# A graph layer's tail: group-wise normalising inside VectorE's last loop, a split reciprocal, scatters without a bound

## The diff under test

The blocks are multiplied by groups of four. The first `AHEAD` = 6 groups come before VectorE's loop, after a reciprocal of their columns alone; the reciprocal of the rest follows, and group `sl + 6` is multiplied at the head of turn `sl` of the loop. GpSimd waits once a group. Each empty row gets the number of a spare row behind the nodes (`NC * P` + partition), `neigh` grows by 128 rows, and the scatter has no bounds check.

```diff
-        neigh = nc.dram_tensor("neigh_dram", (NC * P, D), F32, kind="Internal").ap()
+        neigh = nc.dram_tensor("neigh_dram", ((NC + 1) * P, D), F32, kind="Internal").ap()
...
+            pool.iota(spare[:], pattern=[[0, 1]], base=NC * P, channel_multiplier=1,
+                      allow_small_or_imprecise_dtypes=True).then_inc(s_spare, 1)
...
-                pool.wait_ge(s_nb, b + 1)
+                if b % GRP == 0:
+                    pool.wait_ge(s_nb, g + 1)
                 pool.indirect_dma_start(neigh, bass.IndirectOffsetOnAxis(ap=rowi[:, b:b + 1], axis=0),
-                                        U[:, b * UW:b * UW + D], None,
-                                        bounds_check=N - 1, oob_is_err=False).then_inc(s_sca[g % 4], 16)
+                                        U[:, b * UW:b * UW + D], None).then_inc(s_sca[g % 4], 16)
...
+            FIRST = min(AHEAD * GRP, BLK)
+
+            def normalise(g):
+
+                b0, b1 = g * GRP, min(g * GRP + GRP, BLK)
+                if b0 < b1:
+                    num = ub[:, b0:b1, 0:D].rearrange("p b (h d) -> p b h d", h=HEADS)
+                    dve.tensor_tensor(num, num, rden3[:, b0:b1, :].unsqueeze(3).to_broadcast([P, b1 - b0, HEADS, HD]),
+                                      ALU.mult).then_inc(s_nb, 1)
+
+            dve.wait_ge(s_spare, 1)
...
-            dve.tensor_scalar(empty[:], ub[:, :, D], 0.0, float(4 * N), ALU.is_equal, ALU.mult).then_inc(s_n, 1)
+            dve.tensor_scalar(empty[:], ub[:, :, D], 0.0, spare[:, 0:1], ALU.is_equal, ALU.mult).then_inc(s_n, 1)
...
-            dve.reciprocal(rden[:], den[:]).then_inc(s_n, 1)
+            dve.reciprocal(rden[:, 0:FIRST * HEADS], den[:, 0:FIRST * HEADS]).then_inc(s_n, 1)
...
-            for b in range(BLK):
-                num = ub[:, b, 0:D].rearrange("p (h d) -> p h d", h=HEADS)
-                dve.tensor_tensor(num, num, rden3[:, b, :].unsqueeze(2).to_broadcast([P, HEADS, HD]),
-                                  ALU.mult).then_inc(s_nb, 1)
+            for g in range(AHEAD):
+                normalise(g)
+            if FIRST < BLK:
+                dve.reciprocal(rden[:, FIRST * HEADS:LB], den[:, FIRST * HEADS:LB]).then_inc(s_n, 1)
+                dve.wait_ge(s_n, 6)
             for sl in range(NG + 3):
+                normalise(sl + AHEAD)
                 j = sl - 3
```

More of the change, by code:

```diff
@@ L39 @@
 GRP = 4
+AHEAD = 6
 ALU = mybir.AluOpType
@@ L160, in gnn_layer @@
         rowi = sb("rowi", [P, BLK], I32)
+        spare = sb("spare", [P, 1])
         s_w = sem("s_w")
@@ L218, in gnn_layer @@
         s_usc = sem("s_usc")
+        s_spare = sem("s_spare")
         s_n = sem("s_n")
```

## What the kernel has to compute

```python
h = relu(layernorm(x))
xp = (concat([h[src], edge_attr]) @ W_proj.T + b).reshape(-1, 4, 32)
e = sum(xp * attn_vec, -1)
ex = exp(e - segment_max(e, dst)[dst])
alpha = ex / segment_sum(ex, dst)[dst]
h_neigh = segment_sum((xp * alpha[:, :, None]).reshape(-1, 128), dst)
g = relu((h_neigh + h) @ W_out.T + b_out)
out = x + layernorm(g) * gamma + beta
```

## The kernel as it stood

| | |
|---|---|
| time, median of 3 runs | 4317.66 us (4316.97 to 4332.02) |
| span of the profiled execution | 4329.8 us |
| PE / DVE / ACT / POOL busy, share of the span | 84% / 72% / 55% / 71% |
| chain that ended last, by engine | PE 46%, issue 15%, DVE 13%, DMA 10%, POOL 10% |
| scatters (L420) | 98, busy 122.0 us, mean 1245 ns |
| last accumulation ends, last instruction ends | 4141.5 us, 4327.3 us |

### Its profile

The page is one execution under the profiler, slowest core; times in us unless marked ns, Lnnn a source line. Parts: engine busy times, 40 slices in busy tenths (PEclk is TensorE's granted clock), DMA queues, the critical chain, the costliest instruction groups (busy, mean ns, idle before and its releaser), DMA issues.

```text
span 4329.8 us, 90216 instructions
## 1 busy us (share of the span) xinstructions
PE 3628.9 (84%) x21236; PEld 3160.5 (73%) x21236; DVE 3110.1 (72%) x9489; ACT 2395.0 (55%) x5081; POOL 3084.7 (71%) x3232
## 2 busy tenths in 40 slices
PE   4688888888888888888888888888888888888868
PEld 3577777777777777777777777777777777777757
DVE  6577777777777777777777777777777777777755
ACT  5355555555555555555555556555555555555534
POOL 0777777777777777777777777777777777777655
PEclk9678878877888888878887888888878788788878
DMA  5533333333333333333333333333333333333244
GB/s 134 150 80 88 77 78 86 78 78 86 77 80 85 79 87 81 83 83 78 88 79 80 87 79 87 79 88 79 82 84 79 85 79 78 87 79 85 68 117 122
DMA packets 204876, 374.56 MB, mean 87 GB/s; under 512 B 74705, under 2 KB 138850, under 8 KB 196495
## 3 DMA queue, kind: packets, MB, share of 16 engines
q0 software_dynamic: 103136, 217.81, 20.9%
q1 hardware_dynamic: 100202, 154.02, 14.9%
q10 hardware_dynamic: 1282, 0.46, 0.1%
HBM read 346.20 MB, written 25.88 MB: 86 GB/s over the span
## 4 chain that ended last, share of the span: by engine, by line
PE 46%; issue 15%; DVE 13%; DMA 10%; POOL 10%; DVEq 3%; ACT 1%; POOLq 0%; SPq 0%; ACTq 0%
PE ps L539 29%; PE ps L491 12%; POOL work L403 9%; DMA work<-table_dram,meta 9%; DVE U L861 5%; DVE ext L764 1%; DVE work L841 1%; DVEq L848 1%; DVE work L711 1%; DVEq L861 1%; DVE suf L750 1%; DVE ccomp L777 1%; DVE carry L773 1%; PE ps L525 1%; POOL neigh_dram L420 1%
## 5 line engine op out<-in xcount | busy, mean ns | idle before, releaser
L403 POOL DMA_INDIRECT work<-table_dram,meta x3125 | 2955.9, 946 | 1088.5 <-issue 917.9
L539 PE MATMUL ps<-work,selmem 128*128 128x133 f32 x12500 | 2188.3, 334 | 197.9 <-DVE U L861 98.4
L539 PEld LDWEIGHTS ps<-work,selmem 128*128 128x128 f32 x12500 | 1930.2, 233 | 337.9 <-DVE U L861 252.6
L861 DVE TENSOR_TENSOR U<-U,ps 128x266 f32 x3125 | 1327.4, 425 | 628.2 <-PE ps L539 536.5
L1045 ACT ACTIVATE selmem<-selmem 128x768 f32<-128x768 f32 x1125 | 895.3, 796 | 1302.0 <-PE ps L539 1275.8
L1039 ACT ACTIVATE selmem<-iota,ncrel 128x256 f32<-128x256 f32 x3125 | 1354.6, 493 | 1.3 <-issue 1.3
L491 PE MATMUL ps<-we,work 64*128 64x132 f32 x6250 | 1197.3, 332 | 38.0 <-DVE work L711 26.5
L491 PEld LDWEIGHTS ps<-we,work 64*128 64x128 f32 x6250 | 952.3, 222 | 224.6 <-issue 103.7
L711 DVE TENSOR_TENSOR work<-work,ps 128x396 f32<-128x396 f32 x1125 | 590.3, 525 | 190.4 <-DMA work<-table_dram,meta 186.1
L841 DVE TENSOR_TENSOR work<-work,ps 128x384 f32<-128x384 f32 x1125 | 576.3, 512 | 0.0
L525 PE MATMUL ps<-r,hot 1*128 1x4 f32 x250 | 60.9, 312 | 165.9 <-DVE r L817 163.1
(11 more groups left out here) (110 smaller groups left out, 1945.6 us busy)
## 6 DMA issues: line engine op xcount, KB each, us to landing
work<-in_ef SPq DMA_DIRECT2D x125, 800.0 KB
work<-table_dram,meta POOLq DMA_INDIRECT x3125
seg<-in_seg SPq DMA_DIRECT2D x125, 50.8 KB
neigh_dram<-U SPq DMA_DIRECT2D x1, 6272.0 KB, 25.4
U<-neigh_dram SPq DMA_DIRECT2D x24, 256.0 KB, 2.9
out_h<-selmem SPq DMA_DIRECT2D x24, 256.0 KB, 2.3
table_dram<-U SPq DMA_DIRECT2D x4, 1320.0 KB, 6.7
meta<-in_meta SPq DMA_DIRECT2D x125, 37.5 KB
```

Of the source, the lines that this page charges most:

```text
L403: pool.indirect_dma_start(G[q][:, t, 0:TW], None, table, bass.IndirectOffsetOnAxis(ap=meta_sb[q][:, t:t + 1], axis=0)).then_inc(s_gat[q][c ...
L539: mm = pe.matmul(agg_ps[t % 3][:, b * UW:(b + 1) * UW], sel[cc % 3][:, t - cc * CT, b * P:(b + 1) * P], G[pe_slot[0]][:, t, :], start=True ...
L861: dve.tensor_tensor(two, two, agg_ps[t % 3][:, 0:2 * UW], ALU.add).then_inc(s_acc, 1)
```

## Measured

Change in run time: -0.35%.

| | before | after |
|---|---|---|
| time, median of 20 runs each | 4317.32 us (4303.31 to 4332.02) | 4302.95 us (4287.23 to 4315.41) |
| ratio to before, 95% interval | | 0.9965 [0.9954, 0.9977] |
| span of the profiled execution | 4329.8 us | 4301.3 us |
| end of the last accumulation | 4141.48 us | 4128.55 us |
| from there to TensorE's first tail matmul | 31.45 us | 25.99 us |

The change is 14.4 us faster by the medians. The spans differ by 28.5 us, but 12.9 of that lie ahead of the last accumulation, where the diff adds a single GpSimd instruction of 0.13 us: executions of one kernel spread by some 28 us. Stretches are therefore counted from the end of the last accumulation. The tail is 15.6 us shorter: 5.5 at TensorE's start, 11.4 in its stretch, less 1.3 at the end.

The account below looks back on a forecast made before the run. The prediction took GpSimd's held scatter to bound the tail's entry and TensorE the tail after it; 5 us from an earlier start plus 8 from less starvation and low clock, about 13 us, gave 4305 us, range 4293 to 4316.

Parts of the forecast that it names:

- The start: Tail entry: TensorE starts at about 4167, 5 or 6 us earlier, since the first row load queues behind the bulk load.
- The stretch after it: TensorE's tail after its start: the later starvation for rows and its low clock, about 8 us, should mostly go.
- The reason for the hold: Tail entry: VectorE out of the way at about 4150 instead of 4165, so scatters start some 15 us earlier.
- The other cause considered: Tail entry: the DMA load alone holds the second scatter, so little is won: about 4314 us; no separate chance given.
- The bound: Tail scatters: without it 0.98 becomes about 0.94 us each, some 4 us over 98, off the path once TensorE bounds.
- The way to the other side: Tail loop: multiplies delay scatters; three TensorE clock dips of about 6 us give 4330 us; chance of over 0.5% slower 0.06.

## Afterwards

### Why the prediction was right, and which of its steps were not

The forecast was 4305 us, most likely a gain of less than 0.5%; measured were 4302.95, 14.4 us less than before (ratio 0.9965 [0.9954, 0.9977]). Its sum had two terms, 5 us for an earlier start of TensorE and 8 us for less waiting and less low clock after it.

**The main cause.** In the kernel before, VectorE's 98 single-block multiplies, 19.90 us without a break, hold one of GpSimd's scatters for 18.26 us, until 0.9 us after the last of them. In the changed kernel the second scatter takes 1.48 us, the scatters end 143.5 instead of 156.5 us after the last accumulation, and TensorE gets its rows earlier. What the form of the multiplies is worth shows in two kernels that both have the split reciprocal, no bound and all multiplies ahead of VectorE's loop: with single-block multiplies, which hold a scatter for 14.04 us, the ratio was 1.0005 [0.9984, 1.0027], with whole groups, which hold none, 0.9957 [0.9941, 0.9974], some 20 us apart by the middle values. Two parts of the change each take the long hold away by themselves, and by the middle values each alone gave part of the gain, with intervals that reach to 1 or almost: whole-group multiplies 0.9981 [0.9963, 0.9999], the move into the loop 0.9985 [0.9970, 1.0000].

**The start, right in size and reason.** The prediction had the scatters start 15 us earlier, but TensorE only 5 or 6, because the first load of rows stands behind the bulk load of nodes in the sync queue. TensorE started 5.5 us earlier (25.99 us after the last accumulation, 31.45 before). With the bulk load moved behind the third group's load, the changed kernel's TensorE started at 13.5 us; nothing was won by that (1.0007), since the fourth group's load then waited for the bulk load. That the start counts about in full is likely and not shown: two kernels with TensorE's start delayed by 8.0 and 8.7 us lost about 8 and 7 us by the middle of intervals that also allow no loss, and with whole groups alone, one profile of each, the tail was shorter with the delay (178.8 us) than without (185.0).

**The stretch after it, right in direction, undersized.** Eight us were put down to a short wait for rows 61 us into TensorE's stretch and the low clock behind it. TensorE's stretch, from its first to its last matmul of the tail, went from 145.64 to 134.20 us, 11.4 less; 2.3 of that are two waits for rows after the start, which are gone, and the rest is clock (mean 0.86 of full speed before, 0.93 after). One reason for the size is in the kernel before: the prediction counted the 49 of 127 matmuls missing in the 20 us from 4230, but in the next 20 us another 30 were missing, at clock 0.74, which is about 5 us more. The two stretches are also single executions, and that of the kernel before is the slowest of its 20, so the 11.4 may be more than the usual gain, and that 5 and 8 came so near to the 14.4 of the medians is partly luck. In the ten profiles of this study the four stretches without a later wait took 133.8 to 140.1 us, the six with one 145.6 to 173.8. That the waits bring the low clock is thus likely and not shown: the changed kernel's clock also falls with TensorE busy throughout (104 matmuls in 20 us at 0.83, with 127 at 1.00), and single executions vary.

**The reason for the hold, wrong in a step.** The prediction had the scatter free once VectorE's run of multiplies is short, and so gave the gain to the move and to the split reciprocal. It is the single-block form that holds. With all 25 group multiplies ahead of the loop, scatters beside 19 unbroken ones took 1.50 us each, and that kernel, the change without its move, was at 0.9957 [0.9941, 0.9974], no slower than the change. Beside 74 single-block multiplies a scatter took 14.04 us, beside 28 of them 2.71 us. The other cause considered, the DMA load beside it, is ruled out: with the bulk load moved away the hold was 16.85 us at DMA share 0.01. What it is in the form stays open: the single-block multiplies are smaller, start closer together (203 against 593 ns), and signal GpSimd four times as often, and no run separates these. The Trainium skill (SBUF — State Buffer, "Who interferes with whom") has a `tensor_tensor` with two SBUF inputs contend with GpSimd's reads alone, and infers that descriptor generation, which writes, isn't stalled. The trace doesn't bear out the inference for this scatter, held up to 18.26 us beside such instructions in the single-block form; whether its reading of the row numbers in SBUF (`rowi`) is what is held, no run shows.

**The bound, oversized.** The prediction gave its removal some 4 us of GpSimd's time. The median scatter went from 0.982 to 0.970 us, 1.2 us over 98.

**The way to the other side, real but small.** The prediction feared that multiplies inside the loop hold the scatters up, so that TensorE pauses more often and loses its clock. They do slow the scatters: these end at 143.5 us, and at 138.4 with all groups ahead. TensorE didn't wait after its start in either. Only where the moved bulk load starved TensorE, and with it VectorE's loop, was GpSimd held for long: it waited 72.5 us for VectorE, 47.9 in the changed kernel, and the scatters ended at 163 us; even there TensorE had no further wait for rows after the one for the bulk load.

**What stays open.** Whole groups alone gave about 8 us, whole groups with the split reciprocal and no bound about 18, and the intervals overlap. How much of the difference is real, and which of the two smaller parts earns it, wasn't separated; with single-block multiplies these two parts gave nothing (1.0005). Whether TensorE overtakes the scatters is a near thing: they end at 143.7 us with whole groups alone and at 143.5 in the changed kernel, and only the former's profile has a wait (1.55 us, 95 us into the stretch). There TensorE did 183 matmuls in the first 30 us of its stretch, at clock 1.00 after the first 10; in the changed kernel it did 168, at 0.80 to 0.83, which likely kept it behind the scatters.

### What to carry to other kernels

When a run of GpSimd scatters shows one instruction many times its usual length, look at what VectorE ran beside it: a run of short SBUF-to-SBUF multiplies held it here, and the same work in instructions four times as large did not. An engine freed early gains only what the next queue lets through, so follow the first transfer behind it through its queue and look for a bulk load ahead of it there. When parts of a change are judged apart, undo each as well as doing each alone: here the part that looked like the cause, the move into the loop, could be undone at no cost in time.

### What the runs showed of the hardware beyond that

- The held scatters ended 0.8 to 0.9 us after the last multiply of the run, in six cases: the kernel before, the same with its bulk load moved and with TensorE's start delayed, the move alone, and both runs of multiplies in the kernel with neither whole groups nor move. One or two scatters pass before the hold sets in.
- The unbroken single-block multiplies start 203 ns apart (19.90 us for 98) and the whole-group ones 593 ns apart (11.26 us for 19), so that four blocks cost 812 or 593 ns of VectorE.
- While the bulk load kept the DMA engines at a share above 1.0 (314 GB/s), GpSimd went on issuing scatters at 0.97 us each, the median of all 98.
